# A dense gated recurrent unit run in two parts, one behind each post stage, with the changed rows as blocks of their own

## The chip, the cores and the metric

The kernel runs on one core of one Trainium2 chip. The metric is the device time of one execution in microseconds (us), lower is better. A core has a matrix engine (PE, with its weight loads PEld), a vector engine (DVE), a scalar engine (ACT), a general engine (POOL), and a queue for transfers (SP). POOL issues all indirect transfers here: one instruction gathers or scatters 128 rows of a table by an index column.

## The reference, cut to what matters

A graph network of two layers on 100,000 nodes of 32 features and 25,000 edges sorted by target, then a second network that updates a state four times with a gated recurrent unit (GRU):

```python
h = x @ node_W.T + node_b + drone
for layer in range(2):
    h = h + relu(layer_norm(gat_conv(h, src, dst, ...)))
x1 = layernorm(x + h @ out_W.T + out_b)
h = x1
for _ in range(4):
    msg = einsum('eij,ej->ei', edge_mats, h[nbr])
    agg = segment_sum(msg, dst_, num_segments=N)    # zero for a node without an edge
    h = gru_cell(agg, h, W_ih, W_hh, b_ih, b_hh)
out = layernorm(x1 + h)
```

Few nodes have an edge. For a node without one the attention has one term, and `agg` is zero in all four steps, so that its `out` depends on its own row alone.

## The kernel before, in words

Nodes are padded to `DB` = 49 blocks of 2,048 rows; in the chip's memory a block is a tile of 128 partitions by 512. Edges are padded to 128 by `T` = 196, and worked on in `EB` = 7 blocks of 28 columns. The stages follow one another; between two of them stands `barrier`, in which PE, ACT, DVE and SP wait for each other (POOL takes no part, it waits on counters of its own):

1. Sort of the edges, and the dense stage: both layers for all 49 blocks as if no node had an edge. SP stores `h1` to `h1_tab` and `x1` to `x1_tab`.
2. For the rows with edges, layer by layer: logits (`gat_logits`), softmax, values, and the post stage (`gat_post`), which leaves the corrected rows in `r2`. Behind the first post stage POOL scatters these 196 columns of rows into `h1_tab` (L2212) as they become ready (`rows_ready`), waits for all of them, and gathers 196 columns for the source nodes back into `r2` (L2228, `h1_in` counts blocks). The logits of layer 1 take these block by block. Behind the second post stage POOL scatters 196 columns into `x1_tab` (`put_x1`), then gathers 392 columns from it into `r1` (`got_x1`), then 196 columns of positions from `pos_tab` (`got_pos`).
3. The dense GRU (`dgru_*`): SP waits for all of `put_x1`, then all 49 blocks are loaded from `x1_tab`, taken through the four steps with `agg` zero, normalised and stored to `out`. Three blocks run side by side in a phase (`slots`); 49 blocks make 16 phases of three and one of a single block. In each phase the heads (transposes in, L1370) of the next phase and the tail (centering, root, scaling, L1378 to L1498) of the phase before are interleaved. `gru_phases` puts the middle phases in a loop.
4. The GRU on rows with edges: init (turns the rows that `got_x1` brought, loads `bondv` and `bondw`), the messages, then four steps. In each of the first three, the sums are stored to `agg_tab` (`agg_stored`), POOL gathers 196 columns of them (`agg_in`), and the targets' unit and the next messages run on them. At the end POOL waits for `out_done` and scatters 196 columns of final rows into `out`, over what the dense GRU wrote there.

So the dense GRU needs the corrected rows in `x1_tab`, since a node that is a target but no source gets its final row from it. The order of all of this is written out by hand, engine by engine. The buffers of the dense GRU lie in `r2` and `stage`.

Of the kernel before, what the change touches and what calls it, by code (L numbers as in the profile page):

```python
# [40 lines left out]
FAR = float(np.finfo(np.float32).max)  # L41
EPS = 1e-5
# [41 lines left out]
def build(nc, x, src, dst, attr, consts, weights, prep, bondw, sel, out):  # L84
    ctx = ExitStack()
    with ctx:
# [10 lines left out]
        x1_tab = dram("x1_tab", (NROWS, XF), F32)  # L97
        pos_tab = dram("pos_tab", (NROWS, 1), I32)
# [98 lines left out]
        agg_stored, put_out = sem("agg_stored"), sem("put_out")  # L197
        prep_pe, prep_dve = sem("prep_pe"), sem("prep_dve")
# [244 lines left out]
        x1_blk = x1_tab[0:NP, :].rearrange("(b p n) f -> b p (n f)", p=P, n=16)  # L443
        out_blk = out[0:NP, :].rearrange("(b p n) f -> b p (n f)", p=P, n=16)
# [49 lines left out]
        def dense_sp(sp):  # L494
# [3 lines left out]
            def body(at_):  # L498
                if at_.has(3):
                    after(sp, n_tr, at_, 1)  # L500
                    load(at_, 3)
                if at_.has(-2):
                    after(sp, n_t1e, at_, -2)
                    sp.dma_start(blk(h1_blk, at_.block(-2)), h1o[at_.ring(-2, 2)]).then_inc(n_sh[at_.ring(-2, 2)], 16)
                if at_.has(-4):
                    after(sp, n_t5e, at_, -4)
                    sp.dma_start(blk(x1_blk, at_.block(-4)), x1o[at_.ring(-4, 2)]).then_inc(n_sx[at_.ring(-4, 2)], 16)
# [4 lines left out]
            for r in range(2):  # L512
                sp.wait_ge(n_sh[r], 16 * ((DB + 1 - r) // 2))
                sp.wait_ge(n_sx[r], 16 * ((DB + 1 - r) // 2))
# [105 lines left out]
        def dense_dve(dve):  # L620
# [17 lines left out]
            def body(at_):  # L638
                if at_.has(-4):
                    after(dve, n_t5, at_, -4)  # L640
                    if at_.has(-6):
                        dve.wait_ge(n_sx[at_.ring(-4, 2)], 16 * at_.half(-4))
                    v.tensor_copy(x1o[at_.ring(-4, 2)], ps[:, 6, :]).then_inc(n_t5e, 1)
# [435 lines left out]
        def gat_post(l):  # L1079
# [216 lines left out]
        off[0] = 0  # L1296
        gxr, gxa, gxb, gh, g_r, g_z, g_u, g_y = ([lay(r2, 512) for _ in range(3)] for _ in range(8))
        gx = [gxa, gxb]
        g_v, g_s = lay(r2, 48), lay(r2, 48)
        g_o = [stage[:, s * 512:(s + 1) * 512] for s in range(3)]  # L1300
        g_q = stage[:, 1536:2048]
        gru_sems = phase_sems("q", "in0 in1 in2 tr x mr mn mz r z n u zh m h y c e sq v sd rs o st free")
        gi = gru_sems[0:3]
        (q_tr, q_x, q_mr, q_mn, q_mz, q_r, q_z, q_n, q_u, q_zh, q_m, q_h, q_y, q_c, q_e, q_sq, q_v, q_sd, q_rs,
         q_o, q_st, q_free) = gru_sems[3:]
        phase_over(gru_sems)
        FULL = DB // 3
        TRIPS = -(-DB // 3)
        LOOPED = (FULL - 5) // 2

# [3 lines left out]
        def slots(t):  # L1314
            return 3 if not isinstance(t, int) or t < FULL else DB - 3 * FULL if t < TRIPS else 0

        def gru_phases(eng, phase):

            for t in range(3):
                phase(t, t % 2)  # L1320
            with eng.Fori(0, LOOPED) as i:
                phase(2 * i + 3, 1)
                phase(2 * i + 4, 0)
            for t in range(2 * LOOPED + 3, TRIPS + 1):
                phase(t, t % 2)

        def spread(t, first):

            n, gap = slots(t), 2 if slots(t) == 3 else 1
            return {first + gap * s: s for s in range(3)} if n else {}  # L1330

        def dgru_sp(sp):
            def load(t, s):
                sp.dma_start(gxr[s], blk(x1_blk, 3 * t + s)).then_inc(gi[s], 16)

            def store(t, s):
                sp.wait_ge(q_o, 3 * t + s + 1)
                sp.dma_start(blk(out_blk, 3 * t + s), g_o[s]).then_inc(q_st, 16)

            def phase(t, par):  # L1340
                after = 3 if not isinstance(t, int) else slots(t + 2)
                for s in range(after):
                    sp.wait_ge(q_tr, 3 * t + 3 + s + 1)
                    load(t + 2, s)
                if isinstance(t, int) and t == 0:
                    return
                before = 3 if not isinstance(t, int) else slots(t - 1)
                for s in range(before):
                    store(t - 1, s)
                sp.wait_ge(q_st, 48 * t - 48 + 16 * before)  # L1350
                sp.sem_inc(q_free, before)

            sp.wait_ge(put_x1, ALL)
            for s in range(3):
                load(0, s)
            for s in range(3):
                sp.wait_ge(q_tr, s + 1)
                load(1, s)
            gru_phases(sp, phase)
            sp.sem_inc(out_done, 1)  # L1360

        def dgru_pe(pe):
            mm, tr = nc.tensor.matmul, nc.tensor.transpose

            def head(t, s):
                pe.wait_ge(gi[s], 16 * t + 16)
                if not isinstance(t, int) or t or s:
                    pe.wait_ge(q_x, 3 * t + s)
                for j in range(4):
                    x_ = tr(ps[:, 6, j * P:(j + 1) * P], gxr[s][:, j * P:(j + 1) * P], ident)  # L1370
                x_.then_inc(q_tr, 1)

            def centre(t, s):
                pe.wait_ge(q_y, 3 * t + s + 1)
                if not isinstance(t, int) or t or s:
                    pe.wait_ge(q_sq, 3 * t + s)
                for j in range(4):
                    x_ = mm(ps[:, 7, j * P:(j + 1) * P], g_y[s][:, j * P:(j + 1) * P], k(K_C32),  # L1378
                            start=True, stop=True)
                x_.then_inc(q_c, 1)  # L1380

            def phase(t, par):
                n = slots(t)
                first = isinstance(t, int) and t == 0
                heads = {2: 0, 4: 1, 6: 2} if slots(t + 1) == 3 else {2: 0} if slots(t + 1) else {}
                centres = {} if first else spread(t, 1 if n == 3 else 0)

                def z(m):
                    s = m % n
                    pe.wait_ge(q_r, 12 * t + m + 1)  # L1390
                    mm(ps[:, 2 * s, :], gate(W_HH, 1), gx[par][s] if m < n else gh[s], start=True, stop=True)\  # L1391
                        .then_inc(q_mz, 1)

                for m in range(STEPS * n):
                    s = m % n
                    if m and n > 1:
                        z(m - 1)
                    if m < n:
                        pe.wait_ge(q_x, 3 * t + s + 1)
                        if not first:  # L1400
                            pe.wait_ge(q_h, 12 * t + m - 2)
                    else:
                        pe.wait_ge(q_h, 12 * t + m - n + 1)
                    h = gx[par][s] if m < n else gh[s]
                    mm(ps[:, 2 * s, :], gate(W_HH, 0), h, start=True, stop=True).then_inc(q_mr, 1)
                    mm(ps[:, 2 * s + 1, :], gate(W_HH, 2), h, start=True, stop=True).then_inc(q_mn, 1)  # L1406
                    if n == 1:
                        z(m)
                    if m in centres:
                        centre(t - 1, centres[m])  # L1410
                    if m in heads:
                        head(t + 1, heads[m])
                if n > 1:
                    z(STEPS * n - 1)
                if not n:
                    for s in range(slots(t - 1)):
                        centre(t - 1, s)

            for s in range(3):
                head(0, s)  # L1420
            gru_phases(pe, phase)

        def dgru_act(act):
            a = nc.scalar.activation

            def head(t, par, s):
                act.wait_ge(q_tr, 3 * t + s + 1)
                if not isinstance(t, int) or t > 1:
                    act.wait_ge(q_y, 3 * t + s - 5)
                a(gx[par][s], ps[:, 6, :], ACT.Identity).then_inc(q_x, 1)  # L1430

            def centre(t, s):
                act.wait_ge(q_c, 3 * t + s + 1)
                if not isinstance(t, int) or t:
                    act.wait_ge(q_free, 3 * t + s - 2)
                a(g_o[s], ps[:, 7, :], ACT.Identity).then_inc(q_e, 1)
                if not isinstance(t, int) or t or s:
                    act.wait_ge(q_v, 3 * t + s)
                a(g_q, ps[:, 7, :], ACT.Square).then_inc(q_sq, 1)

# [917 lines left out]
```

## Time and profile before

| | |
|---|---|
| median of 3 runs | 5928.66 us (5922.95 to 5931.98) |
| time of the profiled execution | 5926.12 us |
| its span | 5924.3 us |
| PE busy | 3783.0 us, 64% |
| DVE busy | 3555.0 us, 60% |
| POOL busy | 2957.5 us, 50% |
| ACT busy | 1503.3 us, 25% |

No engine is busy throughout. The kernel is a row of stages with different limits, so that shares of the whole say little, and each stage is read by what its end waits for. The time of the profiled execution is its span and 1.8 us around it.

### The profile page before, as it was taken

How to read it: one execution, taken by the hardware profiler on the slowest of the kernel's cores; microseconds unless marked ns; L12 is line 12 of the kernel's file. 1: busy time of each engine (PE TensorE's matmuls, PEld its weight loads, DVE VectorE, ACT ScalarE, POOL GpSimd, SP SyncE). 2: the span in 40 equal slices, each digit the busy share in tenths (PEclk: the TensorE clock that was granted, in tenths of full speed). 3: DMA queues.
4: the chain of work that ended last, by engine and by line, in shares of the span. 5: the costliest groups of instructions: out<-in, count | busy, mean ns of one | idle time of the engine just before them, and what ended most of it. 6: DMA issues, size and time to landing. Idle time of an engine off the chain costs nothing.

```text
span 5924.3 us, 39703 instructions
## 1 busy us (share of the span) xinstructions
PE 3783.0 (64%) x10593; PEld 1895.5 (32%) x10593; DVE 3555.0 (60%) x4335; ACT 1503.3 (25%) x2163; POOL 2957.5 (50%) x2949
## 2 busy tenths in 40 slices
PE   2899997766502446561888884746874785688550
PEld 1344445522301322230333332323332332333240
DVE  6566660199800069840777773974995687499420
ACT  0566662100400000141666661002101110210220
POOL 0677777710377776077777770027305701730057
PEclk9999995599855569885999997977996997799755
DMA  2122223311302421021111104014302401320000
GB/s 50 55 72 83 87 80 106 106 51 37 96 26 63 125 75 38 31 58 27 41 48 46 39 22 100 12 25 25 25 13 31 34 20 28 25 26 13 0 32 12
DMA packets 214004, 278.77 MB, mean 47 GB/s; under 512 B 88932, under 2 KB 153476, under 8 KB 209540
## 3 DMA queue, kind: packets, MB, share of 16 engines
q1 hardware_dynamic: 119476, 231.19, 11.6%
q0 software_dynamic: 94416, 46.31, 8.0%
q8 instruction: 42, 0.69, 0.0%
q14 instruction: 70, 0.57, 0.0%
HBM read 115.54 MB, written 120.00 MB: 40 GB/s over the span
## 4 chain that ended last, share of the span: by engine, by line
DVE 35%; PE 27%; issue 15%; POOL 13%; ACT 5%; DMA 2%; DVEq 1%; SPq 1%; ACTq 0%; POOLq 0%
PE ps L522 7%; DVE r L1675 7%; DVE stage L1047 4%; POOL h_tab L2212 3%; POOL x_tab L2212 3%; POOL out L2212 3%; POOL r L2228 3%; DVE alpha L1668 2%; PE ps L1763 2%; DVE stage L1037 2%; DVE r L1075 2%; PE ps L1764 2%; PE ps L1657 2%; DVE r L1540 2%; DVE r L1517 2%
## 5 line engine op out<-in xcount | busy, mean ns | idle before, releaser
L2228 POOL DMA_INDIRECT r<-agg_tab,small x588 | 583.1, 992 | 1109.2 <-SPq L1740 911.5
L1657 PE MATMUL ps<-l,stage 128*128 128x512 f32 x1568 | 745.7, 620 | 166.6 <-DVE alpha L1668 147.2
L1024 PE MATMUL ps<-wt,r 128*128 128x512 f32 x784 | 395.0, 632 | 194.4 <-DVE stage L1047 171.2
L1657 PEld LDWEIGHTS ps<-l,stage 128*128 128x128 f32 x1568 | 295.7, 196 | 522.4 <-issue 342.4
L2204 POOL DMA_INDIRECT r<-x_tab,small x392 | 397.3, 1013 | 129.1 <-issue 127.7
L2228 POOL DMA_INDIRECT r<-x_in,small x392 | 397.0, 1013 | 126.3 <-issue 124.2
L2212 POOL DMA_INDIRECT out<-r,small x196 | 188.5, 962 | 463.6 <-DVEq L2051 401.5
L2212 POOL DMA_INDIRECT h_tab<-r,small x196 | 201.6, 1029 | 399.7 <-ACTq L1225 337.5
L522 PE MATMUL ps<-r,dv 128*128 128x512 f32 x784 | 367.4, 601 | 30.7 <-DVE r L656 23.1
L2212 POOL DMA_INDIRECT x_tab<-r,small x196 | 196.1, 1000 | 236.3 <-ACTq L1232 174.2
L1668 DVE TENSOR_TENSOR alpha<-ps,r 128x1024 f32<-128x1024 f32 x196 | 239.5, 1222 | 118.2 <-PE ps L1657 98.9
L1391 PE MATMUL ps<-r,wt 128*128 128x512 f32 x392 | 227.0, 662 | 111.2 <-ACT r L1462 109.9
L925 DVE TENSOR_TENSOR r<-l,small 128x196 f32<-128x196 f32 x8 | 2.9, 368 | 474.5 <-SPq L160 474.3
L1024 PEld LDWEIGHTS ps<-wt,r 128*128 128x128 f32 x784 | 139.1, 195 | 448.8 <-DVE stage L1047 312.7
L1797 DVE SCALAR_TENSOR_TENSOR r<-ps,wt,nst 128x512 f32<-128x512 f32 x98 | 67.1, 685 | 350.5 <-PE ps L1765 299.4
L863 PE MATMUL ps<-kc,stage 128*128 128x128 f32 x49 | 22.1, 451 | 364.6 <-DMA r<-h1d_dram 345.1
L1540 DVE SCALAR_TENSOR_TENSOR r<-ps,wt,r 128x512 f32<-128x512 f32 x196 | 146.3, 746 | 180.6 <-PE ps L1406 180.4
L2199 POOL DMA_INDIRECT pos_tab<-small x196 | 214.4, 1094 | 64.4 <-issue 62.1
L1047 DVE TENSOR_TENSOR stage<-ps,alpha 128x1024 f32<-128x1024 f32 x196 | 236.9, 1214 | 13.8 <-PE ps L1024 13.8
L1668 DVE TENSOR_TENSOR r<-ps,r 128x1024 f32<-128x1024 f32 x196 | 238.4, 1216 | 9.9 <-PE ps L1657 9.8
L1675 DVE TENSOR_REDUCE r<-r 128x64 f32<-128x1024 f32 x196 | 237.1, 1210 | 0.0
L1675 DVE TENSOR_REDUCE r<-alpha 128x64 f32<-128x1024 f32 x196 | 237.0, 1209 | 0.0
(329 smaller groups left out, 8672.9 us busy)
## 6 DMA issues: line engine op xcount, KB each, us to landing
h_tab<-r SPq DMA_DIRECT2D x49, 512.0 KB, 3.6
ht_dram<-r SPq DMA_DIRECT2D x14, 1792.0 KB, 5.9
r<-ht_dram SPq DMA_DIRECT2D x14, 1792.0 KB, 7.2
stage<-r SPq DMA_DIRECT2D x21, 896.0 KB, 4.3
r<-x_in SPq DMA_DIRECT2D x49, 256.0 KB, 2.9
x_tab<-stage SPq DMA_DIRECT2D x49, 256.0 KB, 3.8
r<-x_tab SPq DMA_DIRECT2D x49, 256.0 KB, 2.6
out<-stage SPq DMA_DIRECT2D x49, 256.0 KB, 2.1
```

The lines of the kernel that those rows point to most:

```text
L522: m = mm(ps[:, first + h, :], weight[h] if isinstance(weight, tuple) else weight, data[:, h * 512:(h + 1) * 512] if data.shape[1] > 512 el ...
L1024: m = mm(ps[:, 2 * (j % 2) + d, :], ht[slot][:, j // 2, j % 2, d, :], wt[:, W_XW[l]:W_XW[l] + 512], start=True, stop=True)
L1047: v.tensor_tensor(prod[g].rearrange("p (d u f) -> p d u f", d=2, u=2 * HEADS), ps[:, 2 * g:2 * g + 2, :].rearrange("p d (u f) -> p d u f", ...
L1391: mm(ps[:, 2 * s, :], gate(W_HH, 1), gx[par][s] if m < n else gh[s], start=True, stop=True)\
L1540: v.scalar_tensor_tensor(out=g_u[s], in0=ps[:, 2 * s + 1, :], scalar=col(C_BHHN), in1=g_r[s], op0=ALU.add, op1=ALU.mult).then_inc(q_u, 1)
L1657: t = mm(ps[:, 3 + 2 * r + j, :], lhs, uw4[:, 2 * r + j, :], start=True, stop=True)
L1668: v.tensor_tensor(mprod[r].rearrange("p (t i k) -> p t i k", t=2, k=BONDF), ps[:, 3 + 2 * r:5 + 2 * r, :].rearrange("p t (i k) -> p t i k" ...
L1675: v.tensor_reduce(msum[:, r * 64:(r + 1) * 64], mprod[r].rearrange("p (u k) -> p u k", k=BONDF), AX.X, ALU.add).then_inc(mg_rd, 1)
L2199: nc.gpsimd.indirect_dma_start(table, bass.IndirectOffsetOnAxis(ap=index(t), axis=0), rows(t), None).then_inc(done, 16)
L2204: nc.gpsimd.indirect_dma_start(rows(t), None, table, bass.IndirectOffsetOnAxis(ap=index(t), axis=0)).then_inc(done, 16)
L2212: nc.gpsimd.indirect_dma_start(table, bass.IndirectOffsetOnAxis(ap=index(t), axis=0), rows(t), None).then_inc(done, 16)
L2228: nc.gpsimd.indirect_dma_start(rows(t), None, table, bass.IndirectOffsetOnAxis(ap=index(t), axis=0)).then_inc((got_even, got_odd)[t // BT ...
```

## The change

The dense stage stores every `x1` block twice, to `x1_tab` and to a new table `x1d_tab`, into which nothing is scattered. The dense GRU reads `x1d_tab`, so it no longer waits for `put_x1`; that wait stands now at the head of init. It becomes a function that is called twice, with buffers that it carves out of what is free: `gru0` takes blocks 0 to 18 (6 phases of three, one of a single block, no loop) behind the post stage of layer 0, and `gru1` blocks 19 to 48 behind the post stage of layer 1. Since the corrected rows are no longer among its input, `gru1` also takes them as 13 further blocks, which PE transposes straight out of `r2` and whose result goes to a new table `outd`: 43 blocks, 14 phases of three and one of a single block. POOL loads `outd` in 14 halves of 14 columns, and scatters them into `out` among the steps: five halves behind the gather of the first step, five behind the second, four behind the third.

```diff
+GRU0, DSTB = 19, -(-T * XF // 512)
 ...
-                    sp.dma_start(blk(x1_blk, at_.block(-4)), x1o[at_.ring(-4, 2)]).then_inc(n_sx[at_.ring(-4, 2)], 16)
+                    for to in (x1_blk, x1d_blk):
+                        sp.dma_start(blk(to, at_.block(-4)), x1o[at_.ring(-4, 2)]).then_inc(n_sx[at_.ring(-4, 2)], 16)
...
+        def gru_blocks(name, first_block, n_dense, n_blocks, regions):
+            bufs, left = tiles(regions, 28, 512)
...
+            FULL = n_blocks // 3
+            TRIPS = -(-n_blocks // 3)
+            LOOPED = max(0, min((FULL - 5) // 2, (n_dense - 15) // 6))
...
+            def edge_rows(t, s):
+                if not isinstance(t, int) or 3 * t + s < n_dense:
+                    return None
+                return 512 * (3 * t + s - n_dense)
...
+                def load(t, s):
+                    if edge_rows(t, s) is None:
+                        sp.dma_start(gxr[s], blk(x1d_blk, first_block + 3 * t + s)).then_inc(gi[s], 16)
...
+                        n = min(512, T * XF - c)
+                        sp.dma_start(outd[:, c:c + n], g_o[s][:, 0:n]).then_inc(q_st, 16)
...
+                        if edge is None:
+                            rows = gxr[s][:, j * P:(j + 1) * P]
+                        else:
+                            c = min(edge + j * P, T * XF - P)
+                            rows = r2[:, c:c + P]
...
+            sp.wait_ge(put_x1, ALL)
             sp.dma_start(bondv, sort_s[:, 2:PAY].rearrange("(p t) c -> p t c", t=T)).then_inc(ld_bond, 16)
...
+        gru0 = gru_blocks("qa", 0, GRU0, GRU0, [r1[:], stage[:], alpha[:]])
+        gru1 = gru_blocks("qb", GRU0, DB - GRU0, DB - GRU0 + DSTB, [r3[:], r2[:, T * XF:], stage[:], alpha[:]])
...
                 post[0](sp)
                 barrier(sp, "sp", post[-1])
-            dgru_sp(sp)
-            barrier(sp, "sp", gru_sems)
+                if post is post0:
+                    gru0[0](sp)
+                    barrier(sp, "sp", gru0[-1])
+            gru1[0](sp)
+            barrier(sp, "sp", gru1[-1])
...
+            def load_half(i):
+                if i >= 2:
+                    pool.wait_ge(put_dst[i % 2], 16 * HALF * (i // 2))
+                pool.dma_start(half_rows[i % 2], outd[:, i * HALF * XF:(i + 1) * HALF * XF]).then_inc(ld_dst[i % 2], 16)
+
+            def scatter_half(i):
+                pool.wait_ge(ld_dst[i % 2], 16 * (i // 2) + 16)
+                for j in range(HALF):
+                    if j == 4 and 1 <= i < 2 * EB - 1:
+                        load_half(i + 1)
+                    nc.gpsimd.indirect_dma_start(
+                        out, bass.IndirectOffsetOnAxis(ap=put_d[:, i * HALF + j:i * HALF + j + 1], axis=0),
+                        half_rows[i % 2][:, j * XF:(j + 1) * XF], None).then_inc(put_dst[i % 2], 16)
...
             pool.wait_ge(got_pos, ALL)
+            pool.wait_ge(out_done, 1)
+            load_half(0)
+            load_half(1)
             for m in range(STEPS - 1):
                 pool.wait_ge(agg_stored, m + 1)
                 gather_blocks([(lambda t: ag[:, t * XF:(t + 1) * XF], agg_tab, at_step(pos_of))], agg_in)
-            pool.wait_ge(out_done, 1)
+                for i in range(5 * m, min(5 * m + 5, 2 * EB)):
+                    scatter_half(i)
+            for r in range(2):
+                pool.wait_ge(put_dst[r], 16 * HALF * EB)
```

PE, ACT and DVE call the parts in the same places. Line numbers move: L1334 of before is L1349 of the change, L1338 is L1355, L806 is L812, L1594 is L1624.

First, SP's queue behind the post stage of layer 0. The last stores of that stage, the clearing of its counters (ISA) and the first loads of the logits of layer 1 stand there before:

```order
L1134 DMA h1d_dram<-r 128x1024
L1134 DMA h1d_dram<-r 128x768
L160 ISA x28
L806 DMA stage<-r 128x1792
L808 DMA r<-h1d_dram 128x14x128
```

And in the change:

```order
L1140 DMA h1d_dram<-r 128x1024
L1140 DMA h1d_dram<-r 128x768
L163 ISA x28
L1349 DMA r<-x1d_tab 128x512 x12
L1355 DMA out<-stage 128x512 x3
L1349 DMA r<-x1d_tab 128x512 x3
L1355 DMA out<-stage 128x512 x3
L1349 DMA r<-x1d_tab 128x512 x3
L1355 DMA out<-stage 128x512 x3
L1349 DMA r<-x1d_tab 128x512
L1355 DMA out<-stage 128x512 x10
L163 ISA x25
L812 DMA stage<-r 128x1792
```

The whole first part, 19 loads and 19 stores, stands ahead of the logits' first load.

Second, SP's queue from the end of the dense GRU to init, before:

```order
L1338 DMA out<-stage 128x512 x10
L160 ISA x25
L1594 DMA r<-sort_s 128x196x16
L1595 DMA l<-bondw_in 128x2176
L1590 DMA stage<-r 128x2x896
```

And in the change, where the blocks of corrected rows have stores to `outd` and no loads:

```order
L1358 DMA outd<-r 128x512 x2
L1358 DMA outd<-stage 128x512
L1358 DMA outd<-r 128x128
L163 ISA x25
L1624 DMA r<-sort_s 128x196x16
L1625 DMA l<-bondw_in 128x2176
L1619 DMA stage<-r 128x2x896
```

The order of init is the same; four more stores of three and one of 128 columns end the second part.

Third, POOL's queue from the gather of `got_x1` on. Before:

```order
L2204 DMA r<-x_tab,small 128x32 x392
L2204 DMA small<-pos_tab,small 128x1 x196
L2228 DMA r<-agg_tab,small 128x32 x588
L2212 DMA out<-r,small 125440x32 x196
```

And in the change, up to the gather of the second step:

```order
L2254 DMA small<-pos_tab,small 128x1 x196
L2327 DMA r<-outd 128x448 x2
L2278 DMA r<-agg_tab,small 128x32 x196
L2335 DMA out<-r,small 125440x32 x18
L2327 DMA r<-outd 128x448
L2335 DMA out<-r,small 125440x32 x14
L2327 DMA r<-outd 128x448
L2335 DMA out<-r,small 125440x32 x14
L2327 DMA r<-outd 128x448
L2335 DMA out<-r,small 125440x32 x14
L2327 DMA r<-outd 128x448
L2335 DMA out<-r,small 125440x32 x10
```

Seventy scatters and four loads stand now between the gather of one step and that of the next, which was directly behind it.

## Rows read from the trace of the kernel before

**Rows 1.** Busy time by stretch: PE, PEld, DVE, ACT, POOL (instructions), PE clock, DMA.

```profile
1632.00:1865.00 233.00, 0.00 (x0) 0.00 (x0) 0.00 (x0) 0.00 (x0) 173.69 (x183) 0.50 0.08 27
2639.00:2785.00 146.00, 0.00 (x0) 0.00 (x0) 0.00 (x0) 0.00 (x0) 108.11 (x113) 0.50 0.06 13
2785.00:3577.00 792.00, 651.86 (x1764) 298.36 (x1764) 599.77 (x948) 496.78 (x786) 595.89 (x588) 0.93 0.15 41
```

**Rows 2.** Waits of SP's queue: line, whom for; us, times, longest.

```profile
SPq L826 <- POOLq L2224: 231.4, 1, 231.4
...
SPq L1334 <- DMA x_tab<-r,small: 146.6, 1, 146.6
```

**Rows 3.** ACT's instructions in order: the last of each post stage (start, us).

```profile
1628.84 0.81 ACT L1222 ACTIVATE r<-ps 128x768 f32<-128x768 f32 x1 [3.26 <-PE ps L1170]
...
2636.31 0.49 ACT L1229 ACTIVATE r<-ps 128x384 f32<-128x384 f32 x1 [1.65 <-PE ps L1178]
```

**Rows 4.** POOL's indirect transfers by line: ns min/median/max, first and last start.

```profile
L2212 POOL DMA_INDIRECT h_tab<-r,small x196: 954/958/2127, 1561.6 to 1824.4; - x196
L2212 POOL DMA_INDIRECT x_tab<-r,small x196: 954/958/1722, 2525.8 to 2783.0; - x196
L2212 POOL DMA_INDIRECT out<-r,small x196: 954/958/1427, 5665.3 to 5914.9; - x196
...
L2228 POOL DMA_INDIRECT r<-h_tab,small x196: 940/944/992, 1826.8 to 2071.9; - x196
...
L2204 POOL DMA_INDIRECT r<-x_tab,small x392: 940/947/1452, 2785.3 to 3309.4; - x196
...
L2204 POOL DMA_INDIRECT small<-pos_tab,small x196: 940/947/1447, 3310.7 to 3570.5; - x196
```

**Rows 5.** POOL alone by stretch: length, busy us (instructions), PE clock, DMA share, GB/s.

```profile
1640.00:1820.00 180.00, 134.62 (x141) 0.50 0.07 26
...
1880.00:2070.00 190.00, 142.31 (x152) 0.50 0.40 123
...
2640.00:2780.00 140.00, 104.19 (x109) 0.50 0.06 13
...
2850.00:3300.00 450.00, 339.51 (x335) 0.94 0.18 46
```

**Rows 6.** DVE in order: the reciprocal of each dense GRU phase, first and fifteenth.

```profile
2872.45 0.44 DVE L1492 RECIPROCAL r<-r 128x48 f32<-128x48 f32 x1
...
3523.76 0.45 DVE L1492 RECIPROCAL r<-r 128x48 f32<-128x48 f32 x1
```

**Rows 7.** The chain, start and end of the dense GRU, and init: start, us, what.

```profile
2785.09 2.63 DMA r<-x_tab
...
3572.92 2.01 DMA out<-stage
...
3577.28 17.47 SPq L1595
3594.80 8.78 DMA stage<-r
...
3648.64 5.29 PE ps L1657 x8
```

**Rows 8.** PE in order: first logits block of layer 1, its start and end.

```profile
1872.15 0.47 PE L863 MATMUL ps<-kc,stage 128*128 128x128 f32 x1 [243.35 <-DMA r<-h1d_dram]
...
1886.45 0.60 PE L846 MATMUL ps<-dv,r 128*128 128x24 f32 x2
```

**Rows 9.** The chain around the end of those logits.

```profile
2094.94 5.85 DMA ht_dram<-r
```

**Rows 10.** POOL in order: last gather of the first step, first of the second.

```profile
4217.12 0.94 POOL L2228 DMA_INDIRECT r<-agg_tab,small  x1 [0.30 <-issue]
4479.92 0.94 POOL L2228 DMA_INDIRECT r<-agg_tab,small  x1 [261.86 <-SPq L1740]
```

**Rows 11.** Waits of SP's queue in the dense stage.

```profile
SPq L496 <- PE ps L566: 719.5, 47, 134.6
```

More of the change, by code:

```diff
@@ L97, in build @@
         x1_tab = dram("x1_tab", (NROWS, XF), F32)
+        x1d_tab = dram("x1d_tab", (NP, XF), F32)
+        outd = dram("outd", (P, T * XF), F32)
         pos_tab = dram("pos_tab", (NROWS, 1), I32)
@@ L197, in build @@
         agg_stored, put_out = sem("agg_stored"), sem("put_out")
+        ld_dst, put_dst = [sem(f"ld_dst{r}") for r in range(2)], [sem(f"put_dst{r}") for r in range(2)]
         prep_pe, prep_dve = sem("prep_pe"), sem("prep_dve")
@@ L443, in build @@
         x1_blk = x1_tab[0:NP, :].rearrange("(b p n) f -> b p (n f)", p=P, n=16)
+        x1d_blk = x1d_tab.rearrange("(b p n) f -> b p (n f)", p=P, n=16)
         out_blk = out[0:NP, :].rearrange("(b p n) f -> b p (n f)", p=P, n=16)
@@ L513, in dense_sp @@
                 sp.wait_ge(n_sh[r], 16 * ((DB + 1 - r) // 2))
-                sp.wait_ge(n_sx[r], 16 * ((DB + 1 - r) // 2))
+                sp.wait_ge(n_sx[r], 32 * ((DB + 1 - r) // 2))
         def dense_pe(pe):
@@ L641, in body @@
                     if at_.has(-6):
-                        dve.wait_ge(n_sx[at_.ring(-4, 2)], 16 * at_.half(-4))
+                        dve.wait_ge(n_sx[at_.ring(-4, 2)], 32 * at_.half(-4))
                     v.tensor_copy(x1o[at_.ring(-4, 2)], ps[:, 6, :]).then_inc(n_t5e, 1)
@@ L1293, in gat_post @@
             return sp_, pe_, act_, dve_, sems
[L1296 to L1309, printed above, removed]
         def gate(w, g):
             return wt[:, w + g * P:w + (g + 1) * P]
[L1314 to L1399, printed above, removed]
-                        if not first:
-                            pe.wait_ge(q_h, 12 * t + m - 2)
-                    else:
[L1403 to L1439, printed above, removed]
-            def root(t, n):
-                act.wait_ge(q_v, 3 * t + n)
-                a(g_v[:, 0:16 * n], g_v[:, 0:16 * n], ACT.Sqrt, bias=dcol(D_EPS), scale=1.0 / XF).then_inc(q_sd, 1)
-            def phase(t, par):
-                n = slots(t)
-                first = isinstance(t, int) and t == 0
-                heads = {3: 0, 5: 1, 7: 2} if slots(t + 1) == 3 else {3: 0} if slots(t + 1) else {}
-                centres = {} if first else spread(t, 2 if n == 3 else 0)
-                def z(m):
-                    act.wait_ge(q_mz, 12 * t + m + 1)
-                    a(g_z[m % n], ps[:, 2 * (m % n), :], ACT.Sigmoid, bias=dcol(D_BZ)).then_inc(q_z, 1)
-                for m in range(STEPS * n):
-                    s = m % n
-                    if m == (8 if n == 3 else 3) and not first:
-                        root(t - 1, 3)
-                    if m and n > 1:
-                        z(m - 1)
-                    act.wait_ge(q_mr, 12 * t + m + 1)
-                    a(g_r[s], ps[:, 2 * s, :], ACT.Sigmoid, bias=dcol(D_BR)).then_inc(q_r, 1)
-                    if n == 1:
-                        z(m)
-                    if m in centres:
-                        centre(t - 1, centres[m])
-                    if m in heads:
-                        head(t + 1, 1 - par, heads[m])
-                    act.wait_ge(q_u, 12 * t + m + 1)
-                    a(g_u[s], g_u[s], ACT.Tanh, bias=col(C_BIHN)).then_inc(q_n, 1)
-                if n > 1:
-                    z(STEPS * n - 1)
-                if not n:
-                    for s in range(slots(t - 1)):
-                        centre(t - 1, s)
-                    root(t - 1, slots(t - 1))
-            for s in range(3):
-                head(0, 0, s)
-            gru_phases(act, phase)
@@ L2114, in _ @@
                 barrier(pe, "pe")
-            dgru_pe(pe)
+                if l == 0:
+                    pe.drain()
+                    gru0[1](pe)
+                    barrier(pe, "pe")
+            pe.drain()
+            gru1[1](pe)
             barrier(pe, "pe")
@@ L2141, in _ @@
                 barrier(act, "act")
-            dgru_act(act)
+                if l == 0:
+                    act.drain()
+                    gru0[2](act)
+                    barrier(act, "act")
+            act.drain()
+            gru1[2](act)
             barrier(act, "act")
@@ L2174, in _ @@
                 barrier(dve, "dve")
-            dgru_dve(dve)
+                if l == 0:
+                    dve.drain()
+                    gru0[3](dve)
+                    barrier(dve, "dve")
+            dve.drain()
+            gru1[3](dve)
             barrier(dve, "dve")
@@ L2269, in _ @@
             gather(at_step(pos_of), pos_tab[0:NP, :], lambda t: kid_s[:, t, 1:2], got_pos)
+            HALF = BT // 2
+            half_rows = [r3[:, T * XF + r * HALF * XF:T * XF + (r + 1) * HALF * XF] for r in range(2)]
+            def load_half(i):
[10 more added lines that the diff above has]
+                        half_rows[i % 2][:, j * XF:(j + 1) * XF], None).then_inc(put_dst[i % 2], 16)
             pool.wait_ge(got_pos, ALL)
+            pool.wait_ge(out_done, 1)
+            load_half(0)
+            load_half(1)
             for m in range(STEPS - 1):
```

320 lines of the change are left out of this document (238 added, 82 removed).

## The prediction

> **What bounds the kernel now.** I read the busy time by stretch first. The dense unit runs alone from 2785 to 3577 us, with PE busy 652 of 792 us and DVE 600; ahead of it lie 146 us, and behind the first post stage 233 us, in which PE, DVE and ACT do nothing and only POOL works [rows 1]. SP's waits name what ends these two holes: 231.4 us for the gathers of `h1_in`, 146.6 us for the scatter into `x1_tab` [rows 2]. ACT's last instructions put the ends of the two post stages at 1629.7 and 2636.8 us [rows 3]. So the kernel has 233 idle us in which a part of the unit could run without any new data, and 146 us by which it could start earlier. POOL, meanwhile, is busy without a break from 1562 to 2072 us, and from 2526 to 3570 us but for the change from one table to the next [rows 4]. One thing in the last list matters later: the 392 gathers that init needs are issued by 3309.4 us, 265 us before the dense unit ends; the 196 behind them, until 3570.5 us, fetch positions, which only the first step's gather uses.
>
> POOL's pace is read from counts in stretches [rows 5]. A scatter takes 180 / 141 = 1.277 us and 140 / 109 = 1.284 with DVE idle, a gather 190 / 152 = 1.25. Beside the dense unit a gather takes 450 / 335 = 1.343: the unit costs POOL 0.093 us an instruction.
>
> **The length of a part.** The reciprocal that stands once in each phase comes at 2872.45 us in the second phase and at 3523.76 in the sixteenth: 651.3 / 14 = 46.52 us a phase of three blocks [rows 6]. From the first load at 2785.09 to the last store landed at 3574.9 are 789.8 us [rows 7]; less 16 phases (744.3) leaves 45.5 us for filling, the phase of one block and the last tail. A part with F full phases thus takes 45.5 + 46.52 F: the first 324.6 us (F = 6), the second 696.8 us (F = 14). To each comes 2.3 us of clearing and barrier, the time from that last store to the issue of L1595. Both together are 232 us more than the one unit was: 13 blocks and a second fill and tail. The 14 intervals lie ahead of, in and behind the old loop, so that the missing loop is priced in their mean, at nothing more.
>
> **The first part, and the logits behind it.** It starts at 1629.7 + 2.3 = 1632 us and ends at 1632 + 324.6 + 2.3 = 1959. The logits' first block ran before from 1872.15 to 1887.0 us, 14.9 us a block [rows 8], and the next blocks wait for 28 gathers each, 35 us. So they are paced by POOL, and a late start is caught up: at 1959 three blocks are there, and seven take 7 x 14.9 = 104 us, which with a first load would end by 2070 us, before the last gather. What decides is whether that last gather is later. It is: at 1632 there are (1824.4 - 1632) / 1.277 = 151 scatters left. No row shows a scatter beside the unit. Its bounds are 1.277 us (nothing lost) and 1.52 (below); I take 1.277 + 0.093 = 1.37, since the gather beside the unit is the nearest row. Then the scatters end at 1839 and the gathers begin at 1841; until 1959 they go at 1.343, which is 88, and the other 108 at 1.25 end at 2094. Before, the last started at 2071.9, so this is **+21 us**, and everything up to the second post stage is 21 us late; the logits' last block and store (5.85 us from 2094.94 [rows 9]) stay behind it as they were. At the bounds of the scatter it is +8 and +43 us.
>
> **The second part.** It starts at 2636.8 + 2.3 + 21 = 2660 us, where the old one started at 2785, and is done at 2660 + 696.8 = 3357 instead of 3574.9: **218 us earlier**, the 21 us counted. Does init follow at once? It issues two loads (17.5 us in the queue), then its first turn load, which needs `got_x1` [rows 7]; without a wait that load goes at 3357 + 2.3 + 17.5 = 3377. POOL: at 2660 there are 112 scatters left ((2783.0 - 2639) / 1.284), at 1.37 until 2814, landed 2816; 392 gathers at 1.343 end at 3342 and land at 3344. So 33 us are to spare, and the unit's end is the later one, if not by much. The positions follow until 3344 + 196 x 1.33 = 3605 us, beside init and the messages; they are wanted at 3959 - 218 = 3741. Cover gone, each us counts fully.
>
> **What else is added.** (1) 49 stores of 256 KB in the dense stage. SP waits there 719.5 us for PE in 47 waits [rows 11]; one more issue a block is hidden in that. Nothing; at worst the last block's store stands open, and a store of this size took 2.01 us [rows 7]. (2) In the steps POOL gets 70 scatters and some loads behind a gather; the next gather, and through it the target unit on all engines, is queued behind them. POOL idles 261.86 us at this place [rows 10]. At 1.28 us the scatters take 90 us, which leaves 170 us for the loads among them. Nothing. (3) POOL's 14 halves load through its own queue; a half is asked for ten scatters, 13 us, ahead. Nothing.
>
> **The sum.** 5926.1 (the profiled execution's own time, 1.8 above its span) - 218 = **5708 us**. The median is 2.5 us above that execution, so I expect 5710. With scatters at 1.277 it is 5695, at 1.52 it is 5730, where `got_x1` still comes 17 us before it is wanted.
>
> **A rule weighed.** The rows say that the unit lengthens a POOL transfer by 0.093 us [rows 5]. In the stretch of the unit DVE is busy 599.8 of 792 us with 948 instructions, 633 ns each [rows 1]; if each transfer had to wait for the one in progress, it would lose 0.757 x 0.316 = 0.24 us, which is the upper bound above (1.277 + 0.24 = 1.52). The Trainium skill, SBUF — State Buffer, "Who interferes with whom", says that a VectorE instruction with two SBUF inputs contends with a GpSimd instruction that reads SBUF, and that whichever comes second is blocked until the first is done. The trace agrees in sign, but with 0.093 of 0.24 us; by the rule in full, the sum is that of rival A.
>
> **The rivals.**
> A. POOL is held beside the unit for the rest of each DVE instruction, 0.24 us, scatters and gathers alike. Part one: scatters to 1862, 64 gathers by 1959, the rest to 2124: +51 us. Part two starts at 2690; scatters to 2860, landed 2862, gathers at 1.49 until 3448. Now `got_x1` is last, and init's turn load goes at 3448 instead of 3377: 5708 + 71 = 5779 us. For it: the parts' buffers and the scatters differ from what rows 5 saw. Against it: 335 gathers beside the very same instructions lost 0.093.
> B. POOL loses nothing: 5708 - 21 = 5687 us. Against it stands the same row.
> C. Slower than before. The scatters in the steps outlast POOL's hole, and the next gather is late. To lose all of the 218 us and 12 more, two steps must lose 115 us each, so that 75 POOL instructions take 262 + 115 = 377 us, 5.0 us each. The nearest row, the scatter into the same `out`, has a median of 0.958 us and a maximum of 1.427 [rows 4].
> D. Nothing is gained: init or the messages wait for something that still ends near 3574, as the positions do. Then 5926. Against it: init waits for 392 gathers alone.
>
> **How the numbers follow.** Forecast 0.72, A 0.10, B 0.08, C 0.05, D 0.03, and 0.02 for other ways to gain. The predicted time is the forecast's 5710. The range takes in its bounds (5695 to 5730), B less what a measurement can tell, and A: 5675 to 5780. It leaves out C and D and little else. A measurement of this kernel can tell about 0.2%, 12 us, from no change. Faster 0.92, same 0.03, slower 0.05.
>
> **What the profile of the changed kernel would show.** The hole of 233 us filled, with PE and DVE busy from 1632; the dense unit's reciprocals 46.5 us apart in both parts; the last `h1_in` gather started near 2093; PE still waiting for gathers in the last logits blocks; the second part beginning near 2660 and ending near 3357; init's turn load waiting for SP's own queue, not for POOL; three steps of unchanged length, with POOL idle some 150 us ahead of each `agg_stored`. I am wrong if a phase of the parts is longer than 46.5 us, if the logits run on well past the last gather, if init waits for `got_x1`, or if a step grows.

## The result, and the profile after

The changed kernel takes 5716.67 us (median of 4 runs, 5708.50 to 5720.20) where the kernel before, run beside it, takes 5930.32: a ratio of 0.9639, 95% interval 0.9623 to 0.9656. The forecast was 5710 us, with a range of 5675 to 5780. The profiled execution took 5716.49 us.

The head of its page, and the busy time by stretch (columns as in [rows 1]). PE did 184 us more work than before, in 210 us less:

```profile
span 5714.7 us, 41239 instructions
...
PE 3967.2 (69%) x11061; PEld 1979.1 (35%) x11061; DVE 3714.5 (65%) x4587; ACT 1638.8 (29%) x2374; POOL 3166.8 (55%) x3159
```

```profile
1632.00:1962.00 330.00, 260.03 (x684) 118.12 (x684) 233.36 (x368) 194.23 (x306) 250.61 (x249) 0.90 0.19 55
2658.00:2805.00 147.00, 121.96 (x330) 55.08 (x330) 106.46 (x168) 88.76 (x142) 110.90 (x110) 0.95 0.18 50
```

The two stretches in which PE, DVE and ACT did nothing at all [rows 1] are now filled: PE is busy 260 of 330 us and 122 of 147. SP's queue in order of time gives the corners of the two parts and of init:

```profile
1632.61 73.14 SPq L1349 DMA_DIRECT2D r<-x1d_tab  x12
...
1962.25 0.57 SPq L812 DMA_DIRECT2D stage<-r  x1
...
2658.07 73.27 SPq L1349 DMA_DIRECT2D r<-x1d_tab  x12
...
3356.05 0.59 SPq L1624 DMA_DIRECT2D r<-sort_s  x1
3356.69 18.40 SPq L1625 DMA_DIRECT2D l<-bondw_in  x1
3375.14 33.14 SPq L1619 DMA_DIRECT2D stage<-r  x7
```

The first part lasts from 1632.6 to the logits' first load (L812) at 1962.3, the second from 2658.1 to init's first load at 3356.1. SP's waits (line, whom for; us, times, longest) have 42.6 us for POOL in the logits where one wait of 231.4 us was [rows 2]. At L1619, the turn loads that need `got_x1`, SP waits for ACT alone, which frees the buffers of the later loads:

```profile
SPq L812 <- POOLq L2274: 42.6, 3, 21.5
...
SPq L1619 <- ACT r L1654: 26.8, 5, 12.3
```

POOL by line (ns min/median/max, first and last start), and POOL alone by stretch as in [rows 5]: 

```profile
L2262 POOL DMA_INDIRECT h_tab<-r,small x196: 955/962/2137, 1563.1 to 1834.7; - x196
L2262 POOL DMA_INDIRECT x_tab<-r,small x196: 955/962/1727, 2544.7 to 2807.8; - x196
...
L2278 POOL DMA_INDIRECT r<-h_tab,small x196: 939/946/1438, 1837.1 to 2088.8; - x196
...
L2254 POOL DMA_INDIRECT r<-x_tab,small x392: 940/947/1447, 2810.2 to 3337.9; - x196
L2254 POOL DMA_INDIRECT small<-pos_tab,small x196: 940/945/1077, 3339.1 to 3585.9; - x196
```

```profile
1640.00:1820.00 180.00, 136.77 (x134) 0.94 0.18 56
...
2680.00:2800.00 120.00, 90.24 (x89) 0.99 0.15 41
2850.00:3300.00 450.00, 338.78 (x333) 0.95 0.15 35
```

A scatter beside the unit takes 180 / 134 = 1.343 us and 120 / 89 = 1.348, a gather 450 / 333 = 1.351. The last `h1_in` gather starts 16.9 us later than before, the last of `got_x1` 28.5 us later [rows 4], but still 37 us ahead of the turn load at 3375.14.

The chain around the logits' end, and the first message, answers to [rows 7, 9]:

```profile
2088.77 2.47 DMA r<-h_tab,small
...
2111.93 5.85 DMA ht_dram<-r
...
3429.28 6.67 PE ps L1687 x8
```

The logits' last store is 17.0 us later (2111.93 against 2094.94), the first message 219.4 us earlier (3429.28 against 3648.64). Behind it the kernel takes 5714.7 - 3429.28 = 2285.4 us, and took 5924.3 - 3648.64 = 2275.7: about 10 us of the 219 are lost there again.

POOL in the steps, in order of time: the gather of each step's sums, with the idle time ahead of it, and the first of the scatters behind the first:

```profile
3740.17 0.99 POOL L2278 DMA_INDIRECT r<-agg_tab,small  x1 [149.78 <-SPq L1770]
...
4002.57 0.98 POOL L2335 DMA_INDIRECT out<-r,small  x1 [4.64 <-DMA r<-agg_tab,small]
...
4267.32 0.99 POOL L2278 DMA_INDIRECT r<-agg_tab,small  x1 [173.00 <-SPq L1770]
...
4788.19 1.00 POOL L2278 DMA_INDIRECT r<-agg_tab,small  x1 [167.14 <-SPq L1770]
```

Before the second gather stood 261.86 us of waiting [rows 10]; 173.00 are left, so the scatters and loads took 89 us of it. The 49 further stores of the dense stage show no cost: the first scatter behind that stage starts at 1563.1 us, before at 1561.6 [rows 4], and in the runs below between 1558.6 and 1563.1.

### The profile page after: what moved, and what is told of

Its sections match the earlier page's. It is cut to its first block, busy times and chain, and to the rows that moved or that the text cites. A ratio compares the mean times of both kernels' runs of the same rounds, so it can differ in the third digit from the quotient of the medians.

```text
span 5714.7 us, 41239 instructions
## 1 busy us (share of the span) xinstructions
PE 3967.2 (69%) x11061; PEld 1979.1 (35%) x11061; DVE 3714.5 (65%) x4587; ACT 1638.8 (29%) x2374; POOL 3166.8 (55%) x3159
## 4 chain that ended last, share of the span: by engine, by line
DVE 37%; PE 29%; issue 14%; POOL 10%; ACT 6%; DMA 2%; DVEq 1%; SPq 1%; ACTq 0%; POOLq 0%
PE ps L528 8%; DVE r L1705 7%; DVE stage L1053 4%; POOL h_tab L2262 4%; POOL out L2262 3%; POOL r L2278 3%; DVE alpha L1698 2%; PE ps L1793 2%; DVE stage L1043 2%; DVE r L1081 2%; PE ps L1794 2%; PE ps L1687 2%; DVE r L1567 2%; DVE r L1544 2%; DVE stage L1745 2%
## 5 line engine op out<-in xcount | busy, mean ns | idle before, releaser
L1418 PE MATMUL ps<-r,wt 128*128 128x512 f32 x496 | 287.0, 662 | 139.4 <-ACT r L1489 138.1
L1540 DVE TENSOR_TENSOR r<-r 128x512 f32<-128x512 f32 x248 | 172.0, 694 | 190.6 <-ACT r L1480 189.7
L1432 PE MATMUL ps<-r,wt 128*128 128x512 f32 x496 | 277.7, 644 | 21.4 <-DVE r L1550 21.4
L1433 PE MATMUL ps<-r,wt 128*128 128x512 f32 x496 | 271.7, 631 | 0.0
L1497 ACT ACTIVATE r<-r,wt 128x512 f32<-128x512 f32 x248 | 179.0, 722 | 309.1 <-DVE r L1567 309.1
L1785 PE MATMUL ps<-kc,stage 128*128 128x128 f32 x196 | 49.1, 428 | 277.6 <-DVE stage L1745 277.6
```

## Experiments

The theory: the gain is the unit's time put into the two holes, so that its end sets init; `got_x1` comes some 30 us behind as the next limit; the scatters in the steps lie in POOL's idle time. The rivals to be told apart: that the early start alone does it (blocks of their own without a first part would do), that the unit's end is not what init waits for, and that the scatters cost the few us that are missing. Each time is a median of 4 or 5 runs, each ratio is to 9 runs of the kernel before on the same chip.

**e1_as_is, e2_first22, e3_first28** run the changed kernel again, and with more blocks in the first part. The edit:

```
-GRU0, DSTB = 19, -(-T * XF // 512)
+GRU0, DSTB = 22, -(-T * XF // 512)      # e3: 28
```

e1: 

> The changed kernel itself, on the chip of the other three, as their standard: 5717 us within a few us, by either theory.

e2: 

> 22 blocks in the first part instead of 19, so 27 + 13 in the second: one phase of 46.5 us moves from the second part to the first. Theory (two limits in the second half, the unit's end and 33 us ahead of it POOL's last gather for init; the logits behind the first part paced by POOL): the first part ends near 2009 instead of 1962, the seven logits blocks at 14.9 us then end about 7 us later than now, the unit ends 39 us earlier, but init's first turn load can go only when the gathers have landed, near 3347 instead of 3375: 28 us earlier, 5689 us. Rival (the unit alone is the limit behind the second post stage, POOL's gathers do not matter): 39 us earlier, 5678. Rival (the first part is on the path already): 0 to 10 us, 5707 to 5717.

e3: 

> 28 blocks in the first part: three phases (139.6 us) move from the second part to the first. Theory: the first part ends near 2102, behind the last gather, so that the seven logits blocks run one after the other behind it and end near 2217 instead of 2118, +99 us; behind the second post stage POOL's gathers for init land near 3440 and are the limit, so that nothing of the shorter second part is got back beyond the 33 us of slack: 5780 us. Rival (the unit alone is the limit there): 99 - 140, 41 us faster, 5676.

Measured: e1 5716.44 us (ratio 0.9644, 0.9631 to 0.9657), e2 5672.64 (0.9569, 0.9555 to 0.9582), e3 5755.66 (0.9711, 0.9696 to 0.9726). SP's queue of e2 in order of time, and its wait at the turn loads, then that wait of e3:

```profile
3317.49 0.59 SPq L1624 DMA_DIRECT2D r<-sort_s  x1
3318.12 19.16 SPq L1625 DMA_DIRECT2D l<-bondw_in  x1
3344.19 29.05 SPq L1619 DMA_DIRECT2D stage<-r  x7
```

```profile
SPq L1619 <- DMA r<-x_tab,small: 6.9, 1, 6.9
```

```profile
SPq L1619 <- DMA r<-x_tab,small: 93.9, 1, 93.9
```

With 22 blocks the unit ends 38.6 us earlier, and now, for the first time, the turn load waits for the gathers of `got_x1`, 6.9 us; it goes 31 us earlier than with 19. With 28 it waits 93.9 us. With 22 blocks the logits still caught up all but 5.7 us of the longer first part (the scatter into `x_tab` begins at 2550.4 us instead of 2544.7). With 28, two phases more, they can't (2637.0, another 86.6): POOL's gathers and with them the turn load (3425.6) are late, and the unit's end no longer counts. So the change as made was bound by the unit's end, with `got_x1` some 31 us behind it, and of the three splits run 22 is the best; those between were not run. e3 came out 24 us below what was expected of it: its turn load is 50 us later than in the change, where 66 were worked out, and the stretch behind its first message is 7 us shorter than in e1. e2 gained 16 us more than was expected. Its profiled span is 38.9 us below that of e1: 32.9 us up to the first message (3395.35 against 3428.21), most of it the turn load, and 6 us in the stretch behind, for which no theory had a term (see the sum, below).

**e4_wait_x1** puts the wait for `put_x1` back, ahead of the second part:

```
+                if first_block:
+                    sp.wait_ge(put_x1, ALL)
                 for s in range(3):
                     load(0, s)
```

> The second part waits again for the scatter into the table of x1 before its first load; the first part, the further blocks and the scatters among the steps stay. Theory: the second part starts near 2803 instead of 2658 (the scatter ends a little earlier with the unit not beside it) and everything behind it is 145 us later: 5862 us, so that of the gain of 214 us about 145 belong to the earlier start and the rest to the blocks moved to the first part, less the further blocks. Rival (the start does not matter, since POOL's gathers set init): 5717 to 5730.

Measured: 5859.71 us (0.9888, 0.9873 to 0.9903), 143.3 over e1. The part's first load, SP's queue of e4:

```profile
2799.01 30.72 SPq L1349 DMA_DIRECT2D r<-x1d_tab  x9
```

It stands at 2799.0 instead of 2658.1, 140.9 us later, and all of that is in the time. Two thirds of the gain thus hang on the second part not waiting for the scatter, which the table without scatters, `x1d_tab`, makes possible. The other third, 5926.98 - 5859.71 = 67 us, stays without the early start, so that the early start alone is not the whole gain. A kernel with the early start and all blocks in the second part was not run.

**e5_no_scatter, e6_scatter2, e7_scatter4** leave the scatters and loads in the steps out, or issue each scatter twice and four times (the others into spare tables, with the counts that are waited for raised to match):

```
+                    for to in [out] + spare:            # e6: one spare table, e7: three
                         nc.gpsimd.indirect_dma_start(
-                            out, bass.IndirectOffsetOnAxis(...
+                            to, bass.IndirectOffsetOnAxis(...
```

e5: 

> The scatters of the corrected rows among the steps and their loads are left out, so that these rows of out keep the values of the dense unit. Theory (they lie in POOL's hole ahead of the next step and cost nothing): the three steps as long as now, 526, 522 and 524 us from one running sum to the next, within 3 us; 5717 within 5 us. Rival (the 5 to 10 us by which the steps and the end are longer than before come from these scatters): 6 to 10 us faster, 5707 to 5711, with steps of 521, 524 and 520 us as before.

e6: 

> Each of these scatters is issued twice, the second time into a spare table: 70 more in POOL's hole of 173 us, by 1.27 us each 89 us. Theory: still inside the hole, 0 to 3 us, 5717 to 5720. Rival (they cost through the transfers of the steps): another 6 to 10 us, 5723 to 5727. Rival (POOL's queue is already the limit): 89 us in each of two steps, 5890.

e7: 

> Each of these scatters is issued four times, three times into spare tables: 210 more behind the first gather and as many behind the second, by 1.27 us 267 us, in holes of 173 and about 166 us. Theory: the gathers of the second and third step are late by 94 and 101 us, the end by about 195 us: 5910 us; the 168 more behind the third gather lie in the time ahead of the final scatter and cost nothing. Rival (POOL has more room than its hole shows, or the step does not wait for the first gather): 5717 to 5760. Rival (transfers contend as well): above 5950.

Measured: e5 5713.89 us (0.9638, 0.9625 to 0.9651), e6 5715.31 (0.9645, 0.9632 to 0.9658), e7 5873.18 (0.9912, 0.9897 to 0.9927). None, one or two sets of scatters make no difference; four cost 158 us. The rival that the scatters cost the missing us is out. POOL in order of time, e6 and e7, the gather of the second step:

```profile
4265.41 1.00 POOL L2279 DMA_INDIRECT r<-agg_tab,small  x1 [79.69 <-SPq L1771]
```

```profile
4378.36 1.46 POOL L2279 DMA_INDIRECT r<-agg_tab,small  x1 [0.30 <-issue]
```

In e6 79.69 of the 173 us are left; in e7 POOL comes straight from its scatters and is late. The expected cost of e7 took every us beyond POOL's hole as lost, and came out too high. DVE in order of time shows why: the running sums that begin the second, third and fourth step, first of the changed kernel, then of e7:

```profile
4225.47 13.27 DVE L1081 TENSOR_TENSOR_SCAN r<-nst,r 128x3136 f32<-128x3136 f32 x2
...
4747.14 13.27 DVE L1081 TENSOR_TENSOR_SCAN r<-nst,r 128x3136 f32<-128x3136 f32 x2
...
5270.69 13.27 DVE L1081 TENSOR_TENSOR_SCAN r<-nst,r 128x3136 f32<-128x3136 f32 x2
```

```profile
4218.19 13.27 DVE L1082 TENSOR_TENSOR_SCAN r<-nst,r 128x3136 f32<-128x3136 f32 x2
...
4776.16 13.27 DVE L1082 TENSOR_TENSOR_SCAN r<-nst,r 128x3136 f32<-128x3136 f32 x2
...
5425.15 13.27 DVE L1082 TENSOR_TENSOR_SCAN r<-nst,r 128x3136 f32<-128x3136 f32 x2
```

In the changed kernel the gather starts 4267.32 - 4225.47 = 41.9 us behind the sum. In e7 it starts 160.2 us behind it, 118 late, but the step is only 558.0 us long instead of 521.7, 36 more. In the third step of e7 the first gather (POOL in order of time) is 248.7 us behind the sum instead of 41.1, so 208 late, and the step takes 649.0 instead of 523.6, 125 more:

```profile
5024.81 1.00 POOL L2279 DMA_INDIRECT r<-agg_tab,small  x1 [0.31 <-issue]
```

Both times 82 us of lateness cost nothing. PE in order of time shows what runs in them, in the changed kernel:

```profile
4270.46 1.75 PE L1785 MATMUL ps<-kc,stage 128*128 128x128 f32 x7 [30.17 <-DVE stage L1745]
...
4413.61 1.09 PE L1922 MATMUL ps<-kc,stage 128*128 128x128 f32 x4 [8.27 <-DMA stage<-r]
```

While POOL gathers, PE does the unit of the source rows, whose sums lie in the core's own memory (L1785 on); the target unit, which needs the gathered sums, turns its first block (L1922) only 143 us later. In e7 PE stands at that place in the third step, and again one block on:

```profile
5068.11 1.09 PE L1923 MATMUL ps<-kc,stage 128*128 128x128 f32 x4 [113.79 <-DMA stage<-r]
...
5106.48 1.11 PE L1923 MATMUL ps<-kc,stage 128*128 128x128 f32 x4 [21.46 <-DMA stage<-r]
```

The first block of the target unit stands 146.3 us behind the first gather in the change's second step (4413.61 against 4267.32) and 147.5 in its third, and 43.3 in e7's third (5068.11 against 5024.81). So 104 us of lateness are covered there, and 21 of them are lost again at the second block, which waits for gathers of its own: some 82 are left.

**e8_no_first** leaves the first part out (its calls on all engines):

```
                 if post is post0:
-                    gru0[0](sp)
-                    barrier(sp, "sp", gru0[-1])
```

> The first part is left out (19 blocks of out are not computed). Theory (the first part costs the path only what it takes from POOL's pace): the last gather for the logits starts near 2072 instead of 2089, and all behind it is 17 us earlier: 5700 us. Rival (the first part costs nothing): 5717. Rival (the first part costs its late start as well): 5680 or less.

Measured: 5692.01 us (0.9602, 0.9589 to 0.9615), 23 below e6 on the same chip. SP's wait in the logits, and its load at the start of init:

```profile
SPq L812 <- POOLq L2259: 140.7, 6, 33.3
```

```profile
3336.09 0.60 SPq L1624 DMA_DIRECT2D r<-sort_s  x1
```

The unit's end is 20.0 us earlier than in the changed kernel, the first message 18.9 (3410.41), and the rest is again in the stretch behind it. So the first part takes 19 blocks, more than six phases of 46.3 us, for about 20 us on the path, of which the late gathers of `h1_in` are 17 (their last starts at 2071.3 us in e8, at 2088.8 in the change).

**e9_bond19, e10_bond22** issue init's loads of `bondv` and `bondw` from within the second part, behind its last head, with 19 and with 22 blocks in the first:

```
                     sp.sem_inc(q_free, before)
+                    if n_blocks > n_dense and isinstance(t, int) and t == TRIPS - 2:
+                        sp.wait_ge(q_tr, n_blocks)
+                        sp.wait_ge(put_x1, ALL)
+                        sp.dma_start(bondv, ...).then_inc(ld_bond, 16)
+                        sp.dma_start(l12[:, 0:2176], bondw).then_inc(ld_uw, 16)
...
-            sp.wait_ge(put_x1, ALL)
-            sp.dma_start(bondv, ...).then_inc(ld_bond, 16)
-            sp.dma_start(l12[:, 0:2176], bondw).then_inc(ld_uw, 16)
```

e9: 

> 19 blocks in the first part as in the change, but the two loads of init that hold SP's queue for 18.4 us are issued inside the second part, when its last head is transposed, instead of behind it. Theory (between the unit's end and init's first turn load stands only SP's own queue, since POOL's gathers have landed): the turn load goes at 3357 instead of 3375, and the turn loads no longer share the transfer engines with those two: about 20 us faster, 5696 us. Rival (POOL's gathers are the limit there): they land at 3340, so no more than 2 us could be lost to it either way; then 5717 only if the two loads were hidden. Rival (the loads disturb the unit's last stores): above 5700.

e10: 

> 22 blocks in the first part and the two loads early. Theory: the unit ends at 3317 and the queue is free, but the turn load still waits for POOL's last gather at 3344, as with 22 blocks alone: the same as that kernel (0.9569 of before), within 3 us. Rival (SP's queue was the limit with 22 blocks too): 10 us or more faster than it, 0.955.

Measured: e9 5691.39 us (0.9594, 0.9581 to 0.9607), e10 5677.58 (0.9569, 0.9556 to 0.9582). SP's queue in order of time, e9 and then e10, and e10's wait:

```profile
3309.89 0.59 SPq L1375 DMA_DIRECT2D r<-sort_s  x1
3310.53 19.02 SPq L1376 DMA_DIRECT2D l<-bondw_in  x1
...
3349.78 30.20 SPq L1624 DMA_DIRECT2D stage<-r  x7
```

```profile
3342.55 30.31 SPq L1624 DMA_DIRECT2D stage<-r  x7
```

```profile
SPq L1624 <- DMA r<-x_tab,small: 30.5, 1, 30.5
```

With 19 blocks the turn load stands at 3349.78 instead of 3375.14. From the unit's last store to it are 3.3 us (from 3346.51) instead of 22.4 (from 3352.78): the two issues, 19 us, are on the path there. The other 6 us are a last store that is itself earlier, for which no run shows the reason. The time falls by about 0.5%. With 22 blocks the same edit gains nothing. The turn load goes at 3342.55, where e2 had it at 3344.19, because the gathers of `got_x1` end then; the wait that was 6.9 us is 30.5. The two edits draw on the same reserve, and cannot be added. e2 and e10 have the same ratio, 0.9569; e2 is the simpler one, and is faster than both the kernel before and the change.

## Why the prediction was right

**The length of a part** was right. The first part takes 1962.3 - 1632.6 = 329.7 us with its barrier where 326.9 were worked out, the second 698.0 where 699.1 were. A phase is 46.3 us; the reciprocal of each phase, DVE in order of time, six phases apart:

```profile
2745.76 0.45 DVE L1519 RECIPROCAL r<-r 128x48 f32<-128x48 f32 x1
...
3023.78 0.45 DVE L1519 RECIPROCAL r<-r 128x48 f32<-128x48 f32 x1
```

**POOL's price beside the unit** was bounded rightly, and for the scatter taken a little high. A scatter loses 0.066 us there (1.343 against 1.277), where 0.093 was taken from the gather; hence the logits' +16.9 us instead of +21. The gather loses 0.10. Which engine or transfer of the unit costs POOL this time was not separated. Rival B (nothing) and rival A (0.24) both fell. The rule of the Trainium skill (SBUF — State Buffer, "Who interferes with whom") gave A's sign, but in full it would have made the time 5779 us; these rows show a quarter to two fifths of it.

**The late start of the logits** is caught up, as reckoned: their end moved by 17.0 us and the last gather by 16.9, though the stage began at 1962 instead of 1865.

**The second part and init** are within 2 us: beginning 2658.1 (2660), first turn load 3375.1 (3377). The unit's end sets it, as said, and the limit behind it stands where it was put: 33 us worked out, 31 and 33 measured in e2 and e10 (3375.14 less 3344.19 and 3342.55). Rival D is out: the positions end at 3586, beside init, and nobody waits for them. POOL waits for its next work at 3740.

**The steps' scatters** cost nothing, shown by e5 and e6. The prediction took POOL's hole for all the cover there is. There were 82 us more (e7), so that rival C was even further off: the scatters decide only once they are 82 us longer than the hole.

**The sum** was 5708 us for an execution of 5716.5. The step of it that missed is the one that let everything behind the first message be as long as before. It is 9.7 us longer (2285.4 against 2275.7), while the message itself came 1.4 us earlier than the 218 worked out. It is not the scatters: with none (e5) the stretch is 5712.1 - 3427.39 = 2284.7 us. One execution of each kernel was profiled, and the executions of one kernel differ by up to 14 us (e9), so that a single difference of this size says little. But e1, e4, e5, e6 and e9, which all have 19 blocks in the first part, have 2284 to 2287 us, e2, e3, e8 and e10 2277 to 2281.

A part of this is where TensorE's granted clock falls. The first step takes 526.4 us in the change and 522.4 in e2, with PE's and DVE's busy times equal within 0.3 us. The chain in order of time has, in the change and then at the first such place in e2, the eight matrix products that a part of the messages takes:

```profile
3952.89 5.40 PE ps L1687 x8
...
4044.93 5.40 PE ps L1687 x8
...
4136.98 5.40 PE ps L1687 x8
```

```profile
3926.34 3.45 PE ps L1687 x8
```

Eight of them are busy for 3.6 to 3.7 us at a granted clock of 1.00 (2.4 GHz). In each of the three sets of the change, behind a wait of 2.28 us for DVE, the clock falls to 0.50 (1.2 GHz; between 3954.5 and 3956.0 us in the first), and PE goes on from the set without a wait, so that the time is lost. Counted from the running sum that begins the step, the same DVE instruction is 0.2 us later than in e2 ahead of the first of these sets, 1.4 behind it, 2.7 behind the second and 4.0 behind the third, which is the whole difference. In e2 the clock falls in other sets, as in the one at 3956.64; behind those PE has to wait for DVE in any case, 1.12 us there instead of 2.3, and nothing is lost. The first steps of the other kernels agree: without a set of the costly kind they take 522.2 to 522.5 us (e2, e3, e8), with one 523.1 and 523.8 (e10, e9), with two 525.2 (e5), with three 525.6 to 526.6 (the change, e1, e4, e6, e7).

The prediction had no term for this, and its rows gave none: the same wait of some 2.2 us stands ahead of sets at the full clock too. Why the fall comes where it does, and why that goes with the length of the first part, stays open. So does a part of the 9.7 us: in its three steps the kernel before has one costly set and the change four, some 4 us of the 6.2 by which these steps differ, and another 2.4 lie behind them.

## What to carry to other kernels

A stretch in which compute engines wait for a slow engine's queue can be filled with work that needs nothing new, and a copy of the table without the late writes (here 49 extra stores that showed no cost) can cut the wait itself; two thirds of this gain hung on that cut. Once a wait is gone, work out how far behind the next one stands, here some 32 us: two later edits won 44 and about 30 us (31 and 25 of them at the turn load), and both together no more than the larger alone. Work put into an idle engine's hole costs nothing until it outlasts the hole and what its consumers still have to do first, which can be more than the hole shows.

## What was not expected of the hardware

A transfer's issue can hold SP's queue for long: L1625 took 18.4 us of it (19.2 in e2, 19.0 in e9), each time right behind the load of `sort_s`, which moves 128 x 196 pieces of 16 numbers. That those pieces hold it was not tested. It passes unseen only where SP has nothing urgent next. And steps that run the same code are not of one length: where the granted clock fell to 0.50 during a set of matrix products, this cost 1.2 to 1.3 us if PE went on from it without a wait, and nothing if PE then had to wait for DVE in any case. With it goes that the stretch behind the first message took 2284 to 2287 us in the profiled execution of every kernel with a first part of 19 blocks whose scatters fit, and 2276 to 2281 in those with 22, 28 or none, the kernel before among them.
